# Expert slots packed into 12 tiles, their combining moved behind the loop, and score products in 32-column quarters

### Which function is being tuned?

```python
# layer 0, mixture of experts: T = 1024 tokens, E = 32, K = 6, C = 48, I = 176
pos = jnp.take_along_axis(jnp.cumsum(oh, axis=0) - 1, flat_e[:, None], axis=1)[:, 0]
valid = pos < C
slot = jnp.where(valid, flat_e * C + pos, E * C)
buf = jnp.zeros((E * C + 1, h), x.dtype).at[slot].set(x[tok_idx])
xb = buf[:E * C].reshape(E, C, h)
gu = jnp.einsum('ech,ehf->ecf', xb, w_gate_up)
g, u = jnp.split(gu, 2, axis=-1)
act = jax.nn.silu(g) * u
yb = jnp.einsum('eci,eih->ech', act, w_down)
y_pairs = yflat[slot].reshape(T, K, h)
out = jnp.einsum('tk,tkh->th', topk_w.astype(x.dtype), y_pairs)
out = out + jax.nn.silu(gs) * us @ ws_down          # shared expert
...
# layer 1, attention: b = 8, 16 heads of HD = 8, n = m = 256
scores = jnp.einsum('bdhn,bdhm->bhnm', q, k) / np.float32(np.sqrt(HD))
prob = jax.nn.softmax(scores, axis=-1)
x = jnp.einsum('bhnm,bdhm->bdhn', prob, v)
```

### Which lines change?

The 48 slots of an expert are split into a main part of 32 and a rest of 16. Of three tiles, two hold the main parts of four experts each, and the third the rests of all eight, so 12 tiles hold everything. Products with the weights have 32 stationary columns; in a third tile two experts share a quarter, each with zeros in place of the other's rows. The look-up multiplies a 32-column stationary by the one-hot matrix in 512-column products and transposes the outcome. Eight places hold weight pairs (three in a ring as before, five in buffers free at that time), loaded in groups of four pairs. All six shared-expert pieces of GpSimd stand behind the fourth gather. In the loop only token blocks 0 and 1 are combined; blocks 2 to 7 follow behind it, two blocks at a time, between the query products. The shared expert's down products come first in the sum, at turns 5 and 7. VectorE takes a pair's normalization between the steps of the pair before. The ones rows of the keys come by DMA instead of GpSimd memsets, and key loads no longer wait for the queries. Score products of both kinds are written as four of 32 stationary columns.

```diff
-KT0 = E0 * SLOTC // P
-NO = 5
-TAIL = 4
+KT0 = E0 * CAP // P
+MC, TC = 32, CAP - 32
-NPAIR = 3
+NPAIR = 8
+NW = 3
...
+            sp.wait_ge(job_act, 12)
+            sp.wait_ge(kpad_out, 16)
+            for n in range(NW, 2 * NW):
+                load_up(n)
+                load_down(n)
...
+            sp.wait_ge(sh_pe, 6)
+            for n in range(2 * NW, NPAIR):
+                load_up(n)
+            sp.wait_ge(sh_act, 6)
+            for n in range(2 * NW, NPAIR):
+                load_down(n)
+            for g in range(2):
+                sp.wait_ge(gu_pe, 3 * g + 3)
+                for n in range(4):
+                    load_up(4 * g + NPAIR + n)
+                sp.wait_ge(y_pe, 3 * g + 3)
+                for n in range(4):
+                    load_down(4 * g + NPAIR + n)
...
                     .then_inc(xg_in[k % 4], 16)
-                if 3 <= k < 9:
-                    shared(k - 3)
+                if k == 2:
+                    pool.wait_ge(sh_pe, 6)
+                    pool.memset(XBZ, 0.0).then_inc(pad_ok, 1)
+                    pool.wait_ge(oh_ok, B)
+                    pool.memset(ATZ, 0.0).then_inc(pad_ok, 1)
+                if k == 3:
+                    for u in range(6):
+                        shared(u)
...
             for b in range(B):
                 pe.wait_ge(oh_ok, b + 1)
-                for e in range(E0):
-                    k, eo = divmod(e, 2)
-                    last = pe.matmul(PS[eo * SLOTC:eo * SLOTC + SLOTC, 0, k * 2:k * 2 + 2], OH[:, b, :, e],
-                                     RH[:, b, :], start=(b == 0 and e < 2), stop=True, skip_group_check=True)
+                for q in range(2):
+                    pe.matmul(PS[32 * q:32 * q + 32, 0, :], RH[:, b, :],
+                              OH[:, b, 0:MC, 16 * q:16 * q + 16].rearrange("p c e -> p e c"),
+                              start=(b == 0), stop=True, skip_group_check=True)
+                for g in range(4):
+                    last = pe.matmul(PS[64:96, 0, g * P:g * P + P], RH[:, b, :],
+                                     OH[:, b, MC:CAP, 8 * g:8 * g + 8].rearrange("p c (v j) -> p j v c", v=2),
+                                     start=(b == 0 and g == 0), stop=True, skip_group_check=True)
             last.then_inc(ix_pe, 1)
+            pe.wait_ge(ixs_ok, 1)
+            for i in range(4):
+                last = pe.transpose(PS[:, 1, 96 * i:96 * i + 96], IXS[:, i * P:i * P + P], IDF[0:96, 0:96])
+            last.then_inc(ixt_pe, 1)
...
+                def product(e, j, lhsT, first, final):
+                    jj = e % 4
+                    return pe.matmul(PS[32 * jj:32 * jj + 32, 4, 0:2 * INTER], lhsT[:, 32 * jj:32 * jj + 32],
+                                     upw(e // 2)[:, e % 2, j, :], start=first, stop=final, skip_group_check=True)
...
             for k in range(KT0):
                 up(k)
                 if k + 1 < KT0:
                     xb_turn(k + 1)
-                if 3 <= k < KT0 - TAIL + 3:
-                    for b in range(B):
-                        last = combine(k - 3, b)
-                    last.then_inc(co_pe, 1)
-                if k == KT0 - 1:
+                if k == 5:
                     pe.wait_ge(sh_act, 6)
...
+                if k in (6, 8):
+                    first_pair(range(3) if k == 6 else range(3, 7))
+                if k >= 9:
+                    first_pair([k - 2])
...
-            for b in range(B):
-                for k in range(KT0 - TAIL, KT0):
+            first_pair([KT0 - 1]).then_inc(mo_pe, 1)
+            for b in range(2, B):
+                for k in range(KT0):
                     last = combine(k, b)
...
                     for m in range(LB):
-                        last = pe.matmul(PS[:, 2 + 2 * (M % 2) + hh, m * L:m * L + L],
-                                         QST[b % NPLACE][0:NT, 2 * g + hh, m * P:m * P + P],
-                                         KST[b % NPLACE][0:NT, 2 * g + hh, :], start=True, stop=True)
+                        for j in range(4):
+                            q0 = m * P + 32 * j
+                            last = pe.matmul(PS[32 * j:32 * j + 32, 4 - 2 * (M % 2) + hh, m * L:m * L + L],
+                                             QST[b % NPLACE][0:NT, 2 * g + hh, q0:q0 + 32],
+                                             KST[b % NPLACE][0:NT, 2 * g + hh, :], start=True, stop=True)
```

More of the change, by code:

```diff
@@ L143, in build, with tile_at, oht, yparts @@
         THSX = XN[:, :, :].rearrange("p b l -> p (b l)").rearrange("p (u n) -> p u n", u=4)
[L144 to L149, removed]
+        def tile_at(k):
+            return 7632 + 896 * k if k < 7 else 3152 + 896 * (k - 7)
+        def oht(k):
+            return r2(tile_at(k), 512).bitcast(BF16)
+        def yparts(k):
+            return r2(tile_at(k) + 512, 384).bitcast(BF16).rearrange("p (s n) -> p s n", s=3)
+        IOTE = R1[:, 7296:8064].bitcast(BF16).rearrange("p (c e) -> p c e", c=CAP)
+        IOTT = r2(14208, 512).bitcast(U16)
+        XG = r2(14720, 4 * RW0, "p (s n) -> p s n", s=4)
+        XB = r2(15872, 512, "p (s k n) -> p s k n", s=2, k=LB)
+        CTXF = CTX[:, :, :].rearrange("p b l -> p (b l)")
+        XNF = XN[:, :, :].rearrange("p b l -> p (b l)")
+        XBZ = CTXF[:, 1408:1920].rearrange("p (v k n) -> p v k n", v=2, k=LB)
+        ATZ = R1[0:HI, 7296:7808].rearrange("p (v f n) -> p v f n", v=2, f=2)
+        WGPAIR = 2 * LB * 2 * INTER
+        WDPAIR = 2 * 2 * L
+        SPARE = [R1[:, i * (WGPAIR + WDPAIR):(i + 1) * (WGPAIR + WDPAIR)] for i in range(3)]
+        def upw(n):
+            p = n % NPAIR
+            if p < NW:
+                return WG[:, 2 * p:2 * p + 2, :, :]
+            flat = (SPARE[p - NW][:, 0:WGPAIR] if p < 2 * NW else
+                    SHW[:, :, :].rearrange("p k f -> p (k f)") if p == 2 * NW else CTXF[:, 0:WGPAIR])
+            return flat.rearrange("p (e k f) -> p e k f", e=2, k=LB)
+        def downw(n):
+            p = n % NPAIR
+            if p < NW:
+                return WD[0:HI, 2 * p:2 * p + 2, :, :]
+            flat = (SPARE[p - NW][0:HI, WGPAIR:] if p < 2 * NW else
+                    XNF[0:HI, (p - 2 * NW) * WDPAIR:(p - 2 * NW + 1) * WDPAIR])
+            return flat.rearrange("p (e f n) -> p e f n", e=2, f=2)
         base = [0]
@@ L174, in build @@
         SELB = sb("SELB", [P, B, E0], BF16)
-        RH = sb("RH", [P, B, 2], BF16)
+        RH = sb("RH", [P, B, 32], BF16)
+        MSK = sb("MSK", [P, 12])
+        WTMP = sb("WTMP", [P, 8])
         IXF = sb("IXF", [P, KT0])
@@ L283, in build, with experts, column @@
         NJ = 16
+        def experts(k):
+            g, t = divmod(k, 3)
+            return [8 * g + 4 * t + j for j in range(4)]
+        def column(k):
+            g, t = divmod(k, 3)
+            return 3 * g + 2 if t == 2 else 3 * (2 * (g % 2) + t) + g // 2
         block = es.enter_context(nc.Block())
@@ L301, in _, with load_up, load_down @@
             sp.wait_ge(ld_w, 16 * 15)
[L303 to L315, removed]
+            def load_up(n):
+                sp.dma_start(upw(n), wgu[2 * n:2 * n + 2].rearrange("e (k p) f -> p e k f", p=P))\
+                  .then_inc(ld_up[n % NPAIR], 16)
+            def load_down(n):
+                sp.dma_start(downw(n), wdn[2 * n:2 * n + 2].rearrange("e (k p) n -> p e k n", p=HI))\
+                  .then_inc(ld_down[n % NPAIR], 16)
+            for n in range(NW):
+                load_up(n)
+                load_down(n)
             sp.dma_start(SHW[:, :, :], wsgu.rearrange("(k p) f -> p k f", p=P)).then_inc(ld_sh, 16)
@@ L341, in _, with stack, ones @@
             sp.dma_start(WB, wb.rearrange("e p n -> p e n")).then_inc(ld_ab, 16)
[L342 to L347, removed]
+            def stack(b, which):
                 for r in range(3):
                     rows = slice(3 * HD * r, 3 * HD * r + 3 * HD)
[L350 to L353, removed]
+                    dst, src, part = (KST, kparts_d, 0) if which == "k" else (QST, qparts_d, r)
+                    sp.dma_start(dst[b % NPLACE][rows, :, :],
+                                 src.ap()[part:part + 3].rearrange("s (d h) (b n) -> (s d) h b n", h=NH, b=B)[:, :, b, :])\
+                      .then_inc(st_in[b % NPLACE], 16)
+            def ones(b):
+                sp.dma_start(KST[b][NT:SROWS, :, :].rearrange("p h (m n) -> p (h m) n", m=LB),
+                             ONB[0:3, :].unsqueeze(1).to_broadcast([3, 2 * NH, P])).then_inc(st_in[b], 16)
             def maxrow(b):
@@ L367, in qout @@
                   .then_inc(qp_out[c], 16)
+            sp.wait_ge(const_ok, 3)
+            sp.wait_ge(kp_out, 16 * QC)
+            ones(0)
+            stack(0, "k")
+            ones(1)
+            stack(1, "k")
             qout(0)
-            sp.wait_ge(kp_out, 16 * QC)
             sp.wait_ge(qp_out[0], 32)
-            stack(0)
-            stack(1)
+            stack(0, "q")
+            stack(1, "q")
             qout(1)
```

(165 more changed lines are left out.)

37 lines of the change are left out of this document (18 added, 19 removed).

### What did one profiled run look like?

The page is one execution under the profiler, slowest core; times in us unless marked ns, Lnnn a source line. Parts: engine busy times, 40 slices in busy tenths (PEclk is TensorE's granted clock), DMA queues, the critical chain, the costliest instruction groups (busy, mean ns, idle before and its releaser), DMA issues.

```text
span 509.5 us, 7312 instructions
## 1 busy us (share of the span) xinstructions
PE 430.2 (84%) x2723; PEld 259.8 (51%) x2723; DVE 295.2 (58%) x599; ACT 153.3 (30%) x331; POOL 140.4 (28%) x210
## 2 busy tenths in 40 slices
PE   1279998589997999979844457999999999899996
PEld 1244444564943776747622224455656545465554
DVE  1856999857315545654444397888888833423212
ACT  1211000005131111101000002787888886221110
POOL 0754778520075521510022331001222231110000
PEclk9998999759678999989987765999999999799999
DMA  6690100020028677721327606564450000000101
GB/s 198 206 274 26 62 32 31 1 83 10 3 58 240 206 231 228 223 83 30 96 69 156 134 19 141 100 131 96 95 96 3 4 3 2 0 1 0 42 0 41
DMA packets 51050, 43.99 MB, mean 86 GB/s; under 512 B 5156, under 2 KB 49736, under 8 KB 51016
## 3 DMA queue, kind: packets, MB, share of 16 engines
q1 hardware_dynamic: 48304, 40.78, 30.9%
q0 software_dynamic: 800, 2.36, 1.4%
q10 hardware_dynamic: 1912, 0.39, 0.4%
HBM read 36.88 MB, written 6.45 MB: 85 GB/s over the span
## 4 chain that ended last, share of the span: by engine, by line
PE 68%; DVE 12%; issue 11%; ACT 3%; DMA 3%; POOL 2%; SPq 0%; DVEq 0%; POOLq 0%; ACTq 0%
PE PS L1059 7%; PE PS L1200 6%; PE PS L1163 6%; PE PS L1045 5%; PE PS L877 5%; PE PS L960 5%; PE PS L1001 5%; PE PS L801 3%; PE PS L901 3%; PE PS L802 3%; PE PS L803 3%; DVE XN L1246 3%; PE PS L923 3%; DVE MX L1464 2%; PE PS L944 2%
## 5 line engine op out<-in xcount | busy, mean ns | idle before, releaser
L1464 DVE TENSOR_REDUCE MX<-PS 128x4 f32<-128x1024 f32 x64 | 77.5, 1219 | 12.5 <-PE PS L1001 11.9
L684 ACT ACTIVATE R<-PS 128x512 f32<-128x512 f32 x128 | 73.8, 597 | 28.6 <-PE PS L1045 26.4
L960 PE MATMUL PS<-R 128*128 128x256 bf16 x384 | 44.9, 273 | 0.8 <-DVE R L1439 0.8
L420 POOL TENSOR_TENSOR RSB<-RSA,MH 128x2 f32<-128x2 f32 (+2 forms) x20 | 14.2, 711 | 106.9 <-issue 74.9
L960 PEld LDWEIGHTS PS<-R 128*128 128x128 bf16 x384 | 37.8, 99 | 9.0 <-issue 3.7
L1059 PE MATMUL PS<-R 128*32 128x256 f32 x512 | 41.1, 394 | 0.8 <-ACT R L693 0.6
L1045 PE MATMUL PS<-R 75*128 75x256 bf16 x192 | 37.8, 282 | 3.2 <-DMA R<-MR 3.2
L1001 PE MATMUL PS<-R 72*128 72x256 bf16 x192 | 33.3, 303 | 6.1 <-DVE MX L1464 5.2
L508 POOL DMA_INDIRECT R<-rows_d,IX x16 | 15.6, 972 | 75.3 <-DVE WS L1445 37.3
L1200 PE MATMUL PS<-WG,R 128*128 128x256 f32 x128 | 33.4, 408 | 1.3 <-DVE R L1630 1.2
L1630 DVE TENSOR_TENSOR R<-PS,R 128x512 f32<-128x512 f32 x16 | 11.0, 690 | 37.0 <-ACT R L751 37.0
(11 more groups left out here) (229 smaller groups left out, 733.4 us busy)
## 6 DMA issues: line engine op xcount, KB each, us to landing
WG<-in_L_ffn_w_gate_up_dram SPq DMA_DIRECT2D x16, 704.0 KB, 5.5
WD<-in_L_ffn_w_down_dram SPq DMA_DIRECT2D x16, 352.0 KB
R<-kparts_d SPq DMA_DIRECT2D x24, 192.0 KB
R<-qparts_d SPq DMA_DIRECT2D x18, 192.0 KB
R<-kpad_d SPq DMA_DIRECT2D x1, 2048.0 KB, 8.1
kparts_d<-SA SPq DMA_DIRECT2D x4, 384.0 KB, 2.5
qparts_d<-WD SPq DMA_DIRECT2D x4, 384.0 KB, 4.2
SA<-qparts_d SPq DMA_DIRECT2D x6, 192.0 KB
```

The costliest lines, as they stand in the source:

```text
L684: act.activation(PX[:, G % 4, H % 2].rearrange("p m n -> p (m n)"), PS[:, H % 2, :], ACT.Exp, scale=sc).then_inc(p_ok, 1)
L960: last = pe.matmul(place(b), OHT[:, k % NO, b * P:b * P + P], Y[:, k % NO, s, :], start=(k == 0 and s == 0 and b % 2 == 0), stop=True, ski ...
L1464: dve.tensor_reduce(MX[:, 2 * (M % UN):2 * (M % UN) + 2, :].rearrange("p h m -> p (h m)"), PS[:, bk:bk + 2, :].rearrange("p a n -> p (a n) ...
```

### How long did it take before?

| what | value |
|---|---|
| time before, median of 3 runs | 512.17 us (511.15 to 512.59) |
| the profiled execution's own time | 511.36 us |
| its span | 509.5 us |
| its mean granted TensorE clock | 0.907 of full |
| TensorE busy | 430.2 us (84%) |
| TensorE weight loads busy | 259.8 us (51%) |
| VectorE busy | 295.2 us (58%) |
| ScalarE busy | 153.3 us (30%) |
| GpSimd busy | 140.4 us (28%) |
| chain that ended last, by engine | PE 68%, DVE 12%, issue 11% |

### Did it help?

The edit saved 6.4% of the run time.

The changed kernel takes 480.96 us (median of 3 runs, 477.43 to 486.83) against 512.17 us; the ratio is 0.936 with a 95% interval of 0.927 to 0.945. A second set of runs gave 484.92 us (482.47 to 488.81) against 509.96 us, ratio 0.950 (0.943 to 0.957). So the gain is 25 to 31 us.

The account below looks back on a forecast made before the run. TensorE was taken to set the pace around the change. From 512 us, 9 us for the look-up and 35 us for loop and tail together were taken off, with nothing counted for attention: 468 us, between 450 and 500.

Parts of the forecast that it names:

- fill these waits: Tail: 216 combining products (23.5 us) moved behind the loop fill the waits of the normalization and rotation chains.
- the size of the loop's gain: Expert loop: about 25 us shorter, with fewer combining products and transposes and 216 combining products moved behind it.
- the gate's chain: Expert loop: without combining there, this chain shows and the loop gives some time back; no size given.
- The look-up: Slot look-up: 48 wide products take 2 to 5 us instead of 14.62 us for 256 tiny ones; about 9 us saved.
- The tail: Behind the loop, up to the first score product: some 31 us, with the moved combining products filling the waits.
- The score products: Attention: each product becomes four of 32 columns; if these run side by side, score time stays; nothing counted.
- way to slower: Attention: at 57 ns per small product, 512 score products add 61 us, ending at about 529 us; slower given 0.15.

### Why the prediction came out as it did

The forecast was 468 us; 481 us were measured, and 485 us in the second set.

**The main cause of the outcome** is the place of the combining products. In the tail, from the loop's end to the first score product, pairs of blocks are normalized and rotated by chains on VectorE, GpSimd and ScalarE, and TensorE stood idle in half of it (busy 20.68 of 41.3 us). The change lets 216 combining products run there: TensorE is busy 31.20 of 31.7 us. With 198 of these products alone put back into the loop, loop and tail together took 135.5 us instead of 119.0 (120.8 in a second trace), and the kernel 502.25 us instead of 481 to 485. So 16.5 of the 21.5 us that loop and tail lost came from moving those products (14.7 of 19.7 us by the second trace). The prediction said that they would fill these waits, and forecast a tail of 31 us. What the move brings to a kernel with 16 tiles was not run.

**The step that failed** is the size of the loop's gain: 25 us were forecast, 12 were measured (99.2 to 87.3 us). The prediction named the gather that now stands behind six shared-expert pieces on GpSimd and the gate's chain, but gave the pieces no price. They cost about 13 us: cut from 512 to 16 columns, in a kernel that so leaves out nearly all of the shared expert's silu(g)*u, they left a loop of 74.9 us, 24 under the 99.2 of before, and a kernel of 474.3 us. They cost it in two ways. The fifth gather is issued 17 us after the fourth (160 and 143 us), where it came 4.5 us after it with the pieces cut, and lands 7.0 us later; TensorE waits 6.6 us for it. With the pieces spread two by two over three gathers that wait was gone and the loop took 81.3 us, 6 to 7 us less. The other way is VectorE: while the pieces run, operations on SBUF that otherwise take 0.16 to 0.48 us take 1.2 to 1.5 us, and these stand ahead of the next silu. TensorE stands idle 3.6 us for them, and in that wait its granted clock falls from 1.00 to 0.50 (1.2 GHz); in the first trace it stays there for the next 24 us, through the wait for the gather. With the pieces cut this went as well, and the loop fell by another 6.4 us. That part the prediction did not see. The two were taken away one after the other; no run took away VectorE's part alone, and in the unedited kernel the chain of waits runs through the pieces and the gather, so the 6.4 us need not show without the first step.

**The look-up** was forecast at 9 us; the first up product came 8.8 us earlier in one trace and 6.4 us in the other. Of that, 7.0 us are the stage's own in both traces, counted from the first shared product ahead of it; the rest is when that product starts, 1.8 us earlier in one trace and 0.6 us later in the other. Its parts were off: 48 wide products took 7.2 us instead of 2 to 5, since those of 128 columns added as much as those of 512, about 0.22 us each; what follows them took 1.7 us instead of 3.

**The tail** was forecast at 31 us from loop end to scores, and measured at 31.7 and 32.9 us. Of the 37 us that the prediction read from the first normalization to the scores before, TensorE was busy 17.6 us, not a little more than 18. The prediction put it down to filling alone; with VectorE's old order put back it was 37.1 us, so 4 to 5 us belong to the interleaving; the kernel's time, 487.18 us against 484.92, does not show them clearly.

**The score products** were counted as nothing, and that held: written whole again, the kernel had a ratio of 0.951 against 0.950. The prediction's way to slower, 57 ns for each small product as in the old look-up (256 in 14.62 us), fell: sixteen quarters add 0.44 us, about 27 ns each. The 57 ns was thus no floor for a small product.

**Not foreseen**: from the first score product for the row maxima to the first for the exponentials 3 us more pass, since the row maxima's transfers are issued behind 2.4 us of query loads. With the order put back the stretch was 18.3 us, against 21.4 us as changed and 18.1 us before.

### What carries over to other kernels?

When TensorE work can be put in two places, count the idle time of each: moved into a stretch where chains on other engines left it idle, 198 products cost the tail here 4.7 us instead of the 21 us that they cost the loop, and one run with the move alone undone prices it. Before gathering helper work into one block on another engine, look at what that engine issues next (here a gather) and at which operations on other engines last longer beside it. In a queue that issues in order, a transfer that a stage waits for goes ahead of loads for later blocks.

### What did the runs show of the hardware?

- Some VectorE operations with only SBUF inputs lasted about as long as the GpSimd elementwise product beside them: a product of 128x8 took 1.22 us with a piece beside it and 0.16 us without. The Trainium skill, page "SBUF — State Buffer", section "Who interferes with whom", says that a VectorE instruction with two SBUF inputs contends with a GpSimd instruction that reads SBUF, and that a reduction does not. The trace agrees: beside a piece the reduction that follows that product kept 0.16 us.
- Products of 32 stationary columns ran four at a time: sixteen of 256 columns in bf16 in 0.44 us, as four whole ones. Value products cost 0.14 us less behind quarters than behind whole products, and the first scores behind them 0.11 us more. The Trainium skill, page "TensorEngine Tiling (Array Packing)", section "Tiling Modes", says that a change of tiling mode drains the engine. The 0.57 us against 0.43 us of the value products fits this; the rise of the scores is not explained by it, and no run here shows its cause.
- In the look-up three products of 128 moving columns added 0.65 us to the chain, so each as much as a product of 512 (0.22 to 0.25 us). Their moving operand is read in a finer order; whether that is why was not tried.
